# Attention carries on into the next sample's first two units while the convolution is set up, and pauses there

**Trace summary.** The page is one execution under the profiler, slowest core; times in us unless marked ns, Lnnn a source line. Parts: engine busy times, 40 slices in busy tenths (PEclk is TensorE's granted clock), DMA queues, the critical chain, the costliest instruction groups (busy, mean ns, idle before and its releaser), DMA issues.

```text
span 1657.2 us, 55302 instructions
## 1 busy us (share of the span) xinstructions
PE 1528.8 (92%) x22840; PEld 1078.2 (65%) x22840; DVE 1132.7 (68%) x1897; ACT 1196.9 (72%) x2006; POOL 1022.1 (62%) x837
## 2 busy tenths in 40 slices
PE   0799999989899999998979999999899999999896
PEld 0377777765657777765656777777556777777555
DVE  5577778755567787875466878776537777777544
ACT  0588988953668888883457888987356898898524
POOL 1278888860058888882016888888003888888500
PEclk9999999999999999999989999999999999999999
DMA  9122222235432223323451233222435111110265
GB/s 230 26 67 71 59 62 58 59 86 115 134 110 61 59 59 91 78 60 85 109 159 40 61 93 77 58 63 66 100 82 173 42 40 40 39 39 22 51 140 175
DMA packets 95188, 134.16 MB, mean 81 GB/s; under 512 B 18808, under 2 KB 68184, under 8 KB 94168
## 3 DMA queue, kind: packets, MB, share of 16 engines
q1 hardware_dynamic: 82536, 100.11, 23.4%
q10 hardware_dynamic: 12528, 32.36, 8.7%
HBM read 78.02 MB, written 27.70 MB: 64 GB/s over the span
## 4 chain that ended last, share of the span: by engine, by line
PE 65%; POOL 11%; issue 7%; DVE 5%; ACT 5%; ACTq 3%; DMA 2%; SPq 1%; POOLq 0%; DVEq 0%
PE ps_t L938 8%; PE ps_s L925 7%; PE ps_qk L907 6%; PE ps_o L951 6%; PE ps_t L967 6%; PE ps_qk L903 5%; PE ps_vy L961 5%; PE ps_vy L960 5%; PE ps_vy L914 5%; POOL area L337 4%; PE ps_s L1030 4%; DVE area L720 2%; ACTq L590 2%; PE ps_o L1030 2%; POOL area L351 2%
## 5 line engine op out<-in xcount | busy, mean ns | idle before, releaser
L337 POOL TENSOR_TENSOR area<-area,mx 128x768 f32<-128x768 f32 x256 | 377.3, 1474 | 291.4 <-DVE mx L725 290.2
L720 DVE TENSOR_TENSOR area<-ps_s,bias 128x768 f32<-128x768 f32 x256 | 245.2, 958 | 274.2 <-PE ps_s L925 273.5
L342 POOL TENSOR_TENSOR area<-area,rc 128x768 f32<-128x768 f32 x256 | 377.0, 1473 | 3.1 <-DVE rc L733 3.1
L445 ACT ACTIVATE area<-area 128x768 f32<-128x768 f32 x256 | 215.1, 840 | 111.2 <-POOL area L337 108.4
L725 DVE TENSOR_REDUCE mx<-area 128x12 f32<-128x768 f32 x256 | 244.0, 953 | 8.9
L729 DVE TENSOR_REDUCE sm<-area 128x12 f32<-128x768 f32 x256 | 241.2, 942 | 1.9 <-ACT area L445 1.9
L449 ACT ACTIVATE area<-ps_t 128x768 f32<-128x768 f32 x256 | 203.9, 796 | 40.7 <-PE ps_t L938 40.4
L938 PE MATMUL ps_t<-idn,area 128*128 128x128 f32 x1536 | 223.0, 282 | 0.8
L960 PEld LDWEIGHTS ps_vy<-wp,area 96*128 96x128 f32 x1024 | 164.5, 192 | 63.8 <-issue 45.4
L951 PEld LDWEIGHTS ps_o<-area,v 128*32 128x32 f32 x6144 | 124.7, 110 | 118.2 <-issue 72.7
L960 PE MATMUL ps_vy<-wp,area 96*128 96x96 f32 x1024 | 195.7, 273 | 3.0 <-ACT area L456 3.0
(11 more groups left out here) (134 smaller groups left out, 2109.2 us busy)
## 6 DMA issues: line engine op xcount, KB each, us to landing
x<-x ACTq DMA_DIRECT2D x64, 408.0 KB, 6.7
out<-x SPq DMA_DIRECT2D x60, 384.0 KB, 5.0
area<-toep SPq DMA_DIRECT2D x176, 128.0 KB, 3.2
slab<-in_x SPq DMA_DIRECT2D x32, 576.0 KB, 4.6
chunk<-in_x SPq DMA_DIRECT2D x96, 192.0 KB, 4.4
slab<-in_x SPq DMA_DIRECT2D x32, 192.0 KB, 4.9
x<-in_x SPq DMA_DIRECT2D x4, 768.0 KB, 17.3
x<-in_x ACTq DMA_DIRECT2D x4, 768.0 KB, 18.4
```

Source lines behind the costliest of these rows:

```text
L337: nc.gpsimd.tensor_tensor(s[i % 4], s[i % 4], mx[i % 4][:].unsqueeze(2).broadcast_to([P, GH, N]), ALU.subtract).then_inc(s_sub, 1)
L342: nc.gpsimd.tensor_tensor(s[i % 4], s[i % 4], rc[i % 4][:].unsqueeze(2).broadcast_to([P, GH, N]), ALU.mult).then_inc(s_p, 1)
L720: tt(s[i % 4].rearrange("p (e j a) k -> p e j (a k)", e=2, a=2), ps_s[:, :, 0:2 * P].rearrange("p j (e n) -> p e j n", e=2), term, ALU.add ...
```

**Starting point.**

| | before |
|---|---|
| median of 3 runs | 1659.03 us (1657.10 to 1660.35) |
| profiled execution, own time | 1659.02 us |
| its span | 1657.2 us |
| TensorE matmuls busy | 1528.8 us (92%) |
| VectorE busy | 1132.7 us (68%) |
| ScalarE busy | 1196.9 us (72%) |
| GpSimd busy | 1022.1 us (62%) |
| share of TensorE in the chain that ended last | 65% |
| filler products (L967) in that chain, by one tile | 6% |

**Computes.**

```
x = x + shifted_window_attention(group_norm(x))   # windows of 8x8, 6 heads, relative bias, masks at the edges
x = x + dynamic_conv(group_norm(x))               # depthwise 7x7, one kernel per sample and channel
# dynamic_conv(x): pooled = mean of x over the image
#                  y = relu(batch_norm(pooled @ w1.T));  w = (y @ w2.T + b2) as (96, 7, 7)
#                  out = depthwise_conv(x, w) + bias
```

**Patch.** The next sample's first two units (four groups) go through the whole of attention, up to the product with v, in a new function `head`, which every engine runs right after the last row of the sample; the moments and the small products of `conv_setup` stand between its steps on TensorE. The projection of the first of the two is done during the output transposes and that of the second when the next row resumes, since x1 still holds the old sample. Three more groups of scores (4, 5 and 6) are made between groups of the convolution, and the row loop of the next sample resumes at its unit 2 with these in its buffers. The first group norm of the next sample is finished during the last row instead of during the convolution, and its input chunks are loaded earlier, none in the last row. The moments are summed by TensorE straight from the sums, the squares and x1. The filler products at the start of a sample go, those of the last row stay in the last sample alone. So that the state survives the convolution, the tap tiles lie over a slab and over the transposed probabilities, squares and sums, no longer over the scores; `w2` is loaded over a slab; the convolution uses other PSUM banks. The copies of image rows between partition halves are issued from the sync engine's queue instead of ScalarE's. The very first sample also starts through `head`. Cut to its core:

```diff
-        tb = [area[:, i * TC * P:(i + 1) * TC * P].rearrange("p (c m) -> p c m", c=TC) for i in range(TB)]
+        tb = [slab0[:].rearrange("p (c m) -> p c m", c=TC), area[:, PT:PT + TC * P].rearrange("p (c m) -> p c m", c=TC)]
-        w2s = kk_mem[:, 0:K * K * HID].rearrange("c (t h) -> c t h", h=HID)
+        w2s = slab0[0:C, 0:K * K * HID].rearrange("c (t h) -> c t h", h=HID)
-        ps_conv = [ps_s[:, 1, :], ps_s[:, 2, :], ps_t[:, 0, :], ps_o[:]]
+        ps_conv = [ps_qk[:], ps_t[:, 0, :], ps_t[:, 1, :], ps_o[:]]
...
# TensorE
+            def head(b, start):
+                ua, n = UNITS * b, WG * b
+                transpose(0, n, 0)
+                pe.wait_ge(s_add, n + 3)
+                scores(1, n + 3, ua + 1, 1)
+                keys(ua + 2, 0, 2)
+                if not start:
+                    pe.wait_ge(s_v, ua + 1)
+                    project(ua - 1, KU - 1)
+                attend(0, n, ua, 0)
+                transpose(1, n + 1, 0)
...
+                val(ua + 1, 1)
+                if not start:
+                    pe.wait_ge(s_add, n + 4)
+                    moments(b - 1)
+                queries(ua + 3, 1, 3)
+                if not start:
+                    moments_square(b - 1)
+                attend(1, n + 1, ua, 0)
+                transpose(2, n + 2, 0)
+                if not start:
+                    moments_group(b - 1)
+                keys(ua + 3, 1, 3)
+                attend(0, n + 2, ua + 1, 1)
+                transpose(3, n + 3, 0)
+                if not start:
+                    mean_row(b - 1)
+                pe.wait_ge(s_v, ua + 2)
+                val(ua + 2, 2)
+                if not start:
+                    hidden(b - 1)
+                attend(1, n + 3, ua + 1, 1)
+            def moments(b):
+                pe.wait_ge(s_acc, SUMS * (b + 1))
+                pe.wait_ge(s_y, UNITS * (b + 1))
+                total = ps_s[0:C, 0, 0:1]
+                for w in range(UP):
+                    mm(total, acc[:, 0, :, w], ones[:, 0:1], start=w == 0, stop=False)
+                for w in list(range(BX - UP + 1, BX + 1)) + [0]:
+                    mm(total, x1[:, BY - 1, :, w], ones[:, 0:1], start=False, stop=w == 0)
+                for w in range(UP):
+                    mm(ps_s[0:C, 0, 1:2], acc[:, 1, :, w], ones[:, 0:1], start=w == 0, stop=False)
             def sample(b, last):
-                for i in range(AHEAD):
-                    if i > 0:
-                        pe.wait_ge(s_add, WG * b + i)
-                    scores(i % 2, WG * b + i, UNITS * b + i // 2, i // 2)
-                queries(UNITS * b + 2, 0, 2)
-                warm_up(WARM)
-                row(b, 0, True, False)
+                row(b, 0, False, 2)
                 with pe.Fori(1, ROWS - 1) as r:
-                    row(b, r, False, False)
-                row(b, ROWS - 1, False, True)
-                project(UNITS * (b + 1) - 1, KU - 1, True)
+                    row(b, r, False)
+                row(b, ROWS - 1, last)
...
+                else:
+                    head(b + 1, False)
...
                     if not last:
-                        if g == 1:
-                            gn_group(b + 1)
-                        if g == 6:
-                            y_constant(b + 1)
-                        if g in (8, 14):
-                            i = (g - 8) // 6
-                            queries(UNITS * (b + 1) + i, i, i)
-                            if i == 0:
-                                val(UNITS * (b + 1), 0)
-                        if g in (11, 17):
-                            i = (g - 11) // 6
-                            keys(UNITS * (b + 1) + i, i, i)
+                        if g in (1, 7, 13):
+                            next_scores(b + 1, 4 + (g - 1) // 6)
+                        if g == 3:
+                            pe.wait_ge(s_v, UNITS * (b + 1) + 3)
+                            y_constant(b + 1)
...
+                    if m == 8 and not last:
+                        pe.wait_ge(s_yrow, b + 2)
+                        project(UNITS * (b + 1), 0)
```

More of the change, by code:

```diff
@@ L306, in sample @@
                 for n in range(1, C // TC):
+                    if n == 1:
+                        sp.wait_ge(s_pv, WG * (b + 1) + (0 if last else KU))
                     if n >= TB:
@@ L353, in sums, with row @@
                 if k == KU - 1:
-                    pool.wait_ge(s_acc, (KU + 1) * (ROWS * b + r) + KU)
+                    pool.wait_ge(s_acc, SUMS * b + (KU + 1) * r + KU)
                     nc.gpsimd.tensor_tensor(acc[:, 0, :, 0:1], acc[:, 0, :, 0:1], view(slice(None), slice(0, 1)), ALU.add)
-                    nc.gpsimd.tensor_tensor(acc[:, 1, :, 0:1], acc[:, 1, :, 0:1], sq0, ALU.add).then_inc(s_acc, 1)
-            def row(b, r, first, last):
-                for k in range(KU):
+                    nc.gpsimd.tensor_tensor(acc[:, 1, :, 0:1], acc[:, 1, :, 0:1], sq0.unsqueeze(2), ALU.add).then_inc(s_acc, 1)
+            def row(b, r, last, k0=0):
+                for k in range(k0, KU):
                     for h in range(2):
@@ L367, in row, with head @@
                             mult(i + AHEAD - 1, n + AHEAD - 1)
-                        if h == 1 and not (first and k == 0):
+                        if k == 2 and h == 0 and isinstance(r, int) and r == 0:
+                            sums(b, 0, 0)
+                        if h == 1:
                             sums(b, r if k > 0 else r - 1, (k - 1) % KU)
-            def sample(b):
-                if not (isinstance(b, int) and b == 0):
-                    pool.wait_ge(s_cmm, GROUPS * b)
+            def head(b):
+                sub_max(3, WG * b + 3)
+                for i in (2, 3):
+                    mult(i, WG * b + i)
@@ new lines, in next_groups, with sample @@
+            def next_groups(b):
+                for i in range(4, 4 + AHEAD):
+                    sub_max(i, WG * b + i)
+                    if i < 3 + AHEAD:
+                        mult(i, WG * b + i)
+            def sample(b, last):
+                row(b, 0, False, 2)
+                with pool.Fori(1, ROWS - 1) as r:
+                    row(b, r, False)
+                row(b, ROWS - 1, last)
+                if not last:
+                    head(b + 1)
+                    next_groups(b + 1)
+                    pool.wait_ge(s_cmm, GROUPS * (b + 1))
@@ L394, in _ @@
-            with pool.Fori(1, B) as b:
-                sample(b)
+                    pool.wait_ge(s_cleared, 4 + b)
+            pool.wait_ge(s_cleared, 3)
+            for i in range(AHEAD):
+                sub_max(i, i)
+            for i in range(AHEAD - 1):
+                mult(i, i)
+            head(0)
+            next_groups(0)
+            sample(0, False)
+            with pool.Fori(1, B - 1) as b:
+                sample(b, False)
+            sample(B - 1, True)
         @block.scalar
@@ L467, in square, with row @@
                 if k == KU - 1:
-                    last = nc.scalar.activation(sq0, view(slice(None), slice(0, 1)), ACT.Square)
+                    last = nc.scalar.activation(sq0.unsqueeze(2), view(slice(None), slice(0, 1)), ACT.Square)
                 last.then_inc(s_sqr, 1)
[L471 to L485, removed]
+            def row(b, r, q, rr, last, k0=0):
+                for k in range(k0, KU):
                     ua = UNITS * b + KU * r + k
@@ L503, in row @@
                                 normalise(b, rr if k < 1 or q == 0 else rr + 1, q if k < 1 else 1 - q, (k + 3) % KU)
-                        else:
+                            if resume:
+                                square(b, 0, 0)
+                        else:
+                            if not last and isinstance(r, int) and r == ROWS - 1 and k == 0:
+                                gn_sqrt(b + 1)
                             if not (last and k == KU - 1):
                                 evac_v(ua + 1, (k + 1) % 2)
[L507 to L513, removed]
+                            square(b, r if k > 0 else r - 1, (k - 1) % KU)
@@ L623, in _ @@
                     evac_v(0, 0)
+            for i in range(AHEAD - 1):
+                exp(i, i)
+            evac_q(2, 0)
+            head(0, True)
+            for i in (4, 5):
+                exp(i, i)
             sample(0, False)
@@ L749, in evac_y, with row @@
                 last.then_inc(s_y, 1)
-            def row(b, r, first, last, stats):
-                for k in range(KU):
+            def row(b, rr, odd, last, stats, k0=0):
+                r = 2 * rr + odd
+                for k in range(k0, KU):
                     ua = UNITS * b + KU * r + k
@@ L778, in attention @@
-            def attention(b, stats):
-                for i in range(AHEAD):
-                    add_bias(i, WG * b + i, False, 0)
-                    row_max(i, WG * b + i)
-                for i in range(AHEAD - 1):
-                    row_sum(i, WG * b + i)
-                    invert(i, WG * b + i)
```

(95 more changed lines are left out.)

346 lines of the change are left out of this document (204 added, 142 removed).

**Estimate beforehand.** TensorE was taken to bound the kernel mid-sample, busy 199.98 of 202 us. Gains of 17 us at each of three boundaries, 51 us, less about 4 for the first start, gave 47 us (2.8%): 1612 us, range 1588 to 1642.

**Outcome.** Run time stayed within half a per cent, up by 0.48%.

The changed kernel takes 1670.49 us, median of 13 runs (1654.93 to 1678.55); the kernel before, on the same chips, 1660.77 us (1657.10 to 1663.36). The ratio is 1.0048 with a 95% interval of 1.0029 to 1.0066: slower by about half a per cent, where 2.8% faster was forecast. The spread is new: 24 us between fastest and slowest run against 6 us before.

The account below looks back on a forecast made before the run.

Parts of the forecast that it names:

- drain: At the end of attention, 17 us hold 12.1 us of work; the loss of about 5 us per boundary goes.
- refill: From first scores to first transposes, 14.2 us with about 3 us useful; the 11 us lost per boundary go.
- fillers: Four filler products ahead of the first transposes, 1.1 us each; their 4.4 us per boundary go.
- the setup: Before the convolution: 10 us covered by two units, against some 5 for moments and 3 of delay; 2 us gained.
- the next sample's group norm in the last row: Inside attention's last row, TensorE waits for the norm; about 3 us taken back per boundary.
- the resumption: Where the next sample's row loop resumes after the convolution; 2 us taken back per boundary.
- the start: At the very first sample, a first start with a pause; about 4 us lost once.
- My strongest way to the slower side: VectorE, ScalarE and GpSimd hold up softmax and convolution; 20 us more per boundary, 1672 us; slower by over 0.2%: 0.09.

**Why the prediction was wrong.**

Said in short, the prediction was: a boundary between samples loses some 43 us on TensorE, the change gives back 20 of them (drain, refill, fillers) and 2 of the setup, takes 3 for the next sample's group norm in the last row and 2 at the resumption, and 4 once at the start; 47 us less, 1612 us. The median is 1670.49 us. The step that failed first of all is the 3 us for the norm in the last row, as a wait of TensorE alone; the resumption, the setup and the start were too small as well.

**The main cause is the group norm of the next sample, which the change moved out of the convolution into the last row of attention.** With it left out of that row, samples 1 to 3 being normalised with sample 0's scale, the kernel takes 1632.35 us, ratio 0.9849 (0.9813 to 0.9885) to the kernel before, where the changed one has 1.0048: 33 us, 11 a boundary on average. I had put it down at 3 us a boundary, so it makes 24 of the 58 us between forecast and median, more than any other step. In the setup and during the convolution, where the kernel before had them, VectorE had room for these short operations and GpSimd was nearly still (busy 1.5 of the 54 us from 386 to 440 us); in the last row they stand ahead of the copy into x1 and of the row sums, and fill VectorE for 7.5 us at the first boundary. Over half of that, 4.5 us, is what four operations take beyond their time alone: 1.00, 1.50, 1.32 and 1.47 us where the same forms took 0.16 to 0.22 us with GpSimd still. At all three boundaries such an operation took 1.50 us, in the kernel before 0.20 to 0.21 us each time. TensorE runs out of work, is granted half its clock, and finds the softmax pipeline empty: 283 records instead of 440 in 25 us at the first boundary, 307 instead of 528 in 30 us at the second. That the work on VectorE and ScalarE is the larger part, and not TensorE's own wait, was shown by keeping that work there while TensorE no longer waited for any product of the norm (VectorE took each channel's own moments, the grouping of channels left out): ratio 0.9981 (0.9953 to 1.0009), which gives back only 11 of the 33 us, and TensorE waits 4.8 us for the copy into x1 instead. How the other 22 us divide between VectorE's operations and ScalarE's square root with its two table loads was not told apart; the timeline has TensorE released by VectorE. Nor did any run put the norm back among the groups of the convolution, so what it would cost the changed kernel there is not measured.

The Trainium skill, "SBUF — State Buffer", section "SBUF: two separate sides", says that VectorE's operations with two SBUF inputs and GpSimd's that read SBUF share a pair of ports under a lock held for the whole instruction. The trace agrees: VectorE's product of two SBUF inputs ends with GpSimd's subtraction (343.93 and 343.86 us) where the same form takes 0.20 us alone, and the bias additions, which read PSUM, take 0.96 us with GpSimd running or still.

**The step on the resumption was too small.** 2 us at a boundary were forecast; the first one had 178 records in the 20 us behind 490 us instead of 352, 9.9 us short. VectorE waits 4.5 us for an input chunk queued behind the output stores, and TensorE then runs at half clock until about 512 us. With the chunk loaded earlier that wait and the half clock are gone, and the ratio is 1.0002 (0.9974 to 1.0030), 8 us better at the median, but only 4 us better once the norm is out of the way, which is not clear of noise.

**The setup of the convolution gained nothing.** The forecast was 2 us won. At the first boundary there are 33.4 us from the last copy into x1 to the first convolution product, 9.0 of them useful work of the two units: 24.4 us lost against 22.3 before. The forecast had 10 us of it covered by the two units, less 5 for the moments and 3 of delay. The 18 moment products of one column take 6.4 us, not 5, and the clock falls to half while TensorE is busy with them; it does so too (0.50 from 385 to 390 us) with the norm left out and the chunk loaded early, so it does not follow from those stalls. Made with 128 columns the products take nearly the same time (26 records in 4.76 us instead of 4.65) and the clock stays at 1.00. Alone this measured 1.0012 (0.9984 to 1.0040), not told from the changed kernel by time; on top of the other two it gave 13 us more, ratio 0.9743 (0.9725 to 0.9761) against 0.9823 (0.9806 to 0.9841).

**The start costs more than 4 us.** Up to 122 us the changed kernel had made 748 records against 960 of the kernel before, of which 20 are filler: 192 records, 10.9 us behind at 17.6 records per us, the rate in the middle of a sample. Windows of the changed kernel, and last one of the kernel before:

```profile
62.00:82.00 20.00, 15.55 (x183) 8.95 (x184) 10.10 (x14) 12.16 (x19) 11.48 (x8) 1.00 0.23 58
82.00:102.00 20.00, 12.98 (x181) 9.41 (x180) 11.74 (x16) 7.31 (x11) 8.88 (x7) 0.68 0.01 3
...
82.00:102.00 20.00, 20.00 (x337) 14.29 (x329) 14.41 (x22) 16.15 (x25) 13.98 (x11) 1.00 0.23 60
```

The second has 181 records where the kernel before had 337: the three groups of scores made ahead of the first row go one after the other through VectorE, GpSimd and ScalarE with nothing beside them. No run took this apart.

**What held** is that a boundary can be shortened, if by less than forecast. The last period of the changed kernel, which ends in an ordinary last row, is 26.3 us shorter than before, 8.1 beyond the two units it had done already, where the forecast had some 13 for refill, fillers and resumption. With the three losses taken out (norm, late chunk, one-column products) the kernel takes 1617.41 us, 43 us or 2.6% less than the kernel before; but the kernel before does the norm of samples 1 to 3, which is left out here, so this is no gain at equal work. The sum: from 1612 us, 24 for the norm (33 less the 9 forecast), 13 for setup and moment clock (0.9823 to 0.9743) and 7 for the start make 1656 us; the 4 us of the late chunk lie within the 6 forecast for three resumptions. Some 14 us of the 1670 are not accounted for. My strongest way to the slower side counted 1672 us, and that the measured time came so near is chance: it had VectorE, ScalarE and GpSimd hold up the convolution and stretch its setup by 20 us a boundary beyond my count. From the first convolution product to the first output transpose there are 49.4 us in the changed kernel against 53.8 before, and the setup lost 24.4 us, some 4 more than my count of 22.3 less 2. That VectorE and GpSimd hold TensorE up came true in the last row of attention instead.

The common error was to price a wait by its own length. Mean granted clock 0.953 against 0.980, with the same 1528 us of busy TensorE and half the filler products (126 records instead of 248), says that TensorE's work itself ran slower behind the waits. The Trainium skill, "TensorE: Matmul & The Clock Gate", section "What's actually happening", describes the clock as throttled by default and released by how busy TensorE has been recently; the trace agrees at the norm and the resumption, where idle time comes before the half clock (0.53 and 0.50). The moment products are another case: there it fell to 0.50 with TensorE counted as busy in full.

**What to carry to other kernels.**

Before work is moved from a slack stage into the bound one, look at every engine's line there: a few short operations ahead of the copy that frees TensorE's PSUM bank cost more than their own time (33 us for three norms here), and more again if they are VectorE's on two SBUF inputs and GpSimd is busy. Price a wait of TensorE with the half-clock stretch behind it, and read the granted clock beside busy time, since busy time alone hides it. A load that the first step of a stage needs must not be queued behind the stores of the stage before.

**What the runs showed of the hardware that was not expected.**

- TensorE fell to half clock while counted as busy without a gap: 8 + 10 + 8 records of one-column products in 4.65 us, a granted clock of 0.80 from 390 to 395 us and 0.50 from 395 to 400 us. With 128 columns the same records took 4.76 us (391.98 to 396.74) and the clock stayed at 1.00.
- A VectorE operation on two SBUF inputs of 32 numbers per partition took 0.20 us alone and 1.00 to 1.50 us beside GpSimd, at all three boundaries.
- A kernel with such stalls had a wider spread: 24 us over 13 runs of the changed kernel, 22 us over 10 runs each with the chunk earlier or the wide products alone, against 6 us over 13 runs of the kernel before and over 4 runs with the three losses taken out. That the stalls are the cause is not shown.
